# The skip term of a state-space scan, made on VectorE instead of TensorE

## The diff under test

The diagonal matrices and the eight skip matmul instructions per tile are gone; the head products now start the accumulation in their bank. VectorE multiplies the tile of `xs` with the skip factors of the heads into `y_off` (`skipped`), one tile ahead of its use, and `scale_inter` becomes one fused multiply-add per head, from PSUM, onto that. The skip factors travel as a third row of `rows8`.

```diff
-                for c in range(INNER // P):
-                    dve.tensor_scalar(skip_diag[:, c, :], ident, skip_w_s[:, c:c + 1], None, ALU.mult).then_inc(s_diag.sem, 1)
...
+            def skipped(g, t):
+
+                if g and t == 0:
+                    dve.wait_ge(t_yg.sem, t_yg.of(g - 1))
+                    dve.wait_ge(s_sumsq.sem, s_sumsq.of(g - 1))
+                dve.wait_ge(s_xs.sem, s_xs.of(g, t + 1))
+                dve.tensor_tensor(per_head(y_off[:, t, :]), per_head(xs[:, t, :]), heads(rows8_s[:, 2, :]),
+                                  ALU.mult).then_inc(s_skip.sem, 1)
+
             def scale_inter(g, t):
                 dve.wait_ge(m_off.sem, m_off.of(g, 2 * t + 2))
+                dve.wait_ge(s_skip.sem, s_skip.of(g, t + 1))
                 if t == 0:
                     dve.wait_ge(s_ecum.sem, s_ecum.of(g))
...
-                for half in range(2):
-                    mine = slice(half * HALF, (half + 1) * HALF)
-                    dve.tensor_tensor(per_head(y_off[:, t, :])[:, mine, :], half_heads(half_bank(A[half:half + 1], t % 2)),
-                                      e_cum[:, t, mine].unsqueeze(2).to_broadcast([P, HALF, HEAD]),
-                                      ALU.mult).then_inc(s_yoff.sem, 1)
+                for h in range(HEADS):
+                    mine = y_off[:, t, h * HEAD:(h + 1) * HEAD]
+                    from_state = half_bank(A[h // HALF:h // HALF + 1], t % 2)[:, h % HALF * HEAD:(h % HALF + 1) * HEAD]
+                    dve.scalar_tensor_tensor(out=mine, in0=from_state, scalar=e_cum[:, t, h:h + 1], in1=mine,
+                                             op0=ALU.mult, op1=ALU.add).then_inc(s_yoff.sem, 1)
...
             def scan(g):
                 scan_start(g)
+                skipped(g, 0)
                 for t in range(TILES):
                     masked_decay(g, t)
                     next_state(g, t)
                     scale_inter(g, t)
+                    if t + 1 < TILES:
+                        skipped(g, t + 1)
                     if t:
                         add_inter(g, t - 1)
...
-            def skip(g, t):
+            def heads_out(g, t):
                 if g and t == 0:
                     pe.wait_ge(s_hm.sem, s_hm.of(g - 1))
-                if g == 0 and t == 0:
-                    pe.wait_ge(s_diag.sem, s_diag.of(0))
                 if t >= 2:
                     pe.wait_ge(s_ysum.sem, s_ysum.of(g, t - 1))
-
-                for c in range(INNER // P):
-                    pe.matmul(B[t % 2][:, c * P:(c + 1) * P], conv[:, c, t * P:(t + 1) * P],
-                              skip_diag[:, c, :], start=(c == 0), stop=False)
-
-            def heads_out(g, t):
                 pe.wait_ge(s_m.sem, s_m.of(g, t + 1))
                 pe.wait_ge(s_xdt.sem, s_xdt.of(g, t + 1))
                 for h in range(HEADS):
                     ins = pe.matmul(B[t % 2][:, h * HEAD:(h + 1) * HEAD], m_s[:, t, h, :],
-                                    xdt[:, t, h * HEAD:(h + 1) * HEAD], start=False, stop=(h == HEADS - 1))
+                                    xdt[:, t, h * HEAD:(h + 1) * HEAD], start=(h == 0), stop=(h == HEADS - 1))
                 ins.then_inc(m_y.sem, 1)
```

More of the change, by code:

```diff
@@ L102, in turn, with decoder_layer @@
         return i * (self.per * self.unit) + (k + self.ahead) * self.unit
-def decoder_layer(nc, x, cst, picks, lnwb, w_in, conv_w, conv_b, rows8, skip_w, norm_w, w_out, ctx_in, ctx_t,
+def decoder_layer(nc, x, cst, picks, lnwb, w_in, conv_w, conv_b, rows8, norm_w, w_out, ctx_in, ctx_t,
                   gate_t, gate_b, w_main, w_tail, ws1, ws3, ws2, out):
@@ L140, in decoder_layer @@
         conv_b_s = sb("conv_b_s", [P, CB])
-        rows8_s = sb("rows8_s", [P, 2, HEADS])
+        rows8_s = sb("rows8_s", [P, 3, HEADS])
         neg_a = sb("neg_a", [P, HEADS])
-        skip_w_s = sb("skip_w_s", [P, INNER // P])
-        skip_diag = sb("skip_diag", [P, INNER // P, P])
         norm_w_s = sb("norm_w_s", [P, INNER // P])
@@ L256, in decoder_layer @@
         s_w_in = signal("s_w_in", 1, 16)
-        s_weights = signal("s_weights", 6, 16)
+        s_weights = signal("s_weights", 5, 16)
         s_shared = signal("s_shared", 5, 16)
@@ L302, in decoder_layer @@
         s_ecum = signal("s_ecum", 4)
-        s_diag = signal("s_diag", INNER // P)
         s_xdec = signal("s_xdec", TILES)
@@ L315, in decoder_layer @@
         s_state = signal("s_state", TILES + 1)
-        s_yoff = signal("s_yoff", 2 * TILES)
+        s_yoff = signal("s_yoff", TILES * HEADS)
+        s_skip = signal("s_skip", TILES)
         s_ysum = signal("s_ysum", TILES)
@@ L514, in _ @@
             sp.dma_start(w_in_s[:], w_in).then_inc(s_w_in.sem, 16)
-            for dst, src in ((pick_s, picks), (skip_w_s, skip_w), (norm_w_s, norm_w), (w_out_s, w_out), (gate_s, gate_t),
+            for dst, src in ((pick_s, picks), (norm_w_s, norm_w), (w_out_s, w_out), (gate_s, gate_t),
                              (gate_b_s, gate_b)):
@@ L1283, in next_state @@
                 dve.tensor_tensor(state[:, t + 1, :], C[1][:, 0:WIDE], state[:, t + 1, :], ALU.add).then_inc(s_state.sem, 1)
+            def skipped(g, t):
[5 more added lines that the diff above has]
+                                  ALU.mult).then_inc(s_skip.sem, 1)
             def scale_inter(g, t):
                 dve.wait_ge(m_off.sem, m_off.of(g, 2 * t + 2))
+                dve.wait_ge(s_skip.sem, s_skip.of(g, t + 1))
                 if t == 0:
                     dve.wait_ge(s_ecum.sem, s_ecum.of(g))
[L1289 to L1292, removed]
-                for half in range(2):
-                    mine = slice(half * HALF, (half + 1) * HALF)
-                    dve.tensor_tensor(per_head(y_off[:, t, :])[:, mine, :], half_heads(half_bank(A[half:half + 1], t % 2)),
-                                      e_cum[:, t, mine].unsqueeze(2).to_broadcast([P, HALF, HEAD]),
-                                      ALU.mult).then_inc(s_yoff.sem, 1)
+                for h in range(HEADS):
[3 more added lines that the diff above has]
+                                             op0=ALU.mult, op1=ALU.add).then_inc(s_yoff.sem, 1)
             def add_inter(g, t):
                 dve.wait_ge(m_y.sem, m_y.of(g, t + 1))
-                dve.wait_ge(s_yoff.sem, s_yoff.of(g, 2 * t + 2))
+                dve.wait_ge(s_yoff.sem, s_yoff.of(g, HEADS * (t + 1)))
                 dve.tensor_tensor(yg[:, t, :], B[t % 2][:], y_off[:, t, :], ALU.add).then_inc(s_ysum.sem, 1)
@@ L1750, in inter @@
                 if t:
-                    pe.wait_ge(s_yoff.sem, s_yoff.of(g, 2 * t))
+                    pe.wait_ge(s_yoff.sem, s_yoff.of(g, HEADS * t))
                 for half, c_rows in enumerate((c_t[:, t * P:(t + 1) * P], conv[STATE:P, CB - 1, t * P:(t + 1) * P])):
@@ L1792, in scan @@
                     new_state(g, t)
-                    skip(g, t)
                     if t + 2 < TILES:
@@ L2041, in finale @@
                 turn_yg(g, 1)
-                skip(g, 3)
                 order_full()
@@ L2141 @@
         "conv_b": on_partitions(L0_attn_conv_b),
-        "rows8": lay(np.broadcast_to(np.stack([np.asarray(L0_attn_dt_bias), np.asarray(L0_attn_A_log)])[None],
-                                     (P, 2, HEADS))),
-        "skip_w": on_partitions(np.repeat(np.asarray(L0_attn_D_skip), HEAD)),
+        "rows8": lay(np.broadcast_to(np.stack([np.asarray(a) for a in (L0_attn_dt_bias, L0_attn_A_log, L0_attn_D_skip)])[None],
+                                     (P, 3, HEADS))),
         "norm_w": on_partitions(L0_attn_norm_w),
```

## The program it belongs to

```python
Y_diag = einsum('bcln,bcsn,bhcls,bcshp->bclhp', Cq, Bq, Lmat, X)      # within a chunk
Y_off  = einsum('bcln,bchpn,bhcl->bclhp', Cq, prev, exp(A_cum))       # from the state before it
y = Y_diag + Y_off
...
y = y + D_skip[:, None] * xs        # the skip term: 8 heads of 64 channels, one factor per head
```

## Where the time went without the edit

| | before |
|---|---|
| median of 3 runs | 484.03 us (477.89 to 490.37) |
| profiled execution, its own time | 475.85 us |
| its span | 474.0 us |
| TensorE busy, matmuls | 406.6 us (86%) |
| VectorE busy | 274.6 us (58%) |
| ScalarE busy | 214.2 us (45%) |
| GpSimd busy | 226.3 us (48%) |
| mean granted TensorE clock | 0.911 |
| TensorE in the chain that ended last | 60% |
| skip matmuls, busy | 22.1 us, 128 instructions |

### Its profile

One profiled execution on the slowest core, in us unless ns is written; L12 is line 12 of the kernel. 1 busy time (PEld: TensorE's weight loads), 2 busy tenths in 40 slices (PEclk: granted clock), 3 DMA queues, 4 the chain that ended last, 5 costly groups with the idle time before them and its releaser, 6 DMA issues.

```text
span 474.0 us, 8112 instructions
## 1 busy us (share of the span) xinstructions
PE 406.6 (86%) x2164; PEld 284.1 (60%) x2164; DVE 274.6 (58%) x934; ACT 214.2 (45%) x579; POOL 226.3 (48%) x238
## 2 busy tenths in 40 slices
PE   0988999899899989989998988999689989999800
PEld 0346777654686755458775545788575567777600
DVE  3686646679953577896448578764636233444400
ACT  1557835574943556586264565823213103323200
POOL 3221651130344566735355375976657764553630
PEclk9996899999799989988999899799659999999955
DMA  8502370590101125010010001001920669998235
GB/s 255 175 1 70 132 268 2 186 306 12 28 1 44 57 77 179 3 25 1 1 47 2 1 5 28 0 3 47 294 76 4 161 169 284 261 279 253 71 65 114
DMA packets 37077, 47.25 MB, mean 100 GB/s; under 512 B 10183, under 2 KB 31988, under 8 KB 36560
## 3 DMA queue, kind: packets, MB, share of 16 engines
q1 hardware_dynamic: 28416, 42.38, 28.4%
q0 software_dynamic: 8624, 4.43, 5.5%
HBM read 29.07 MB, written 36.16 MB: 138 GB/s over the span
## 4 chain that ended last, share of the span: by engine, by line
PE 60%; DVE 13%; ACT 7%; issue 5%; DMA 4%; POOL 3%; SPq 3%; POOLq 0%; DVEq 0%; ACTq 0%
PE bank L1975 8%; PE bank L1782 6%; PE bank L1662 5%; PE bank L1933 4%; PE bank L1775 4%; PE bank L1675 4%; PE bank L1987 3%; PE bank L1817 3%; PE bank L1986 2%; PE bank L1635 2%; PE bank L1763 2%; PE bank L1963 2%; PE bank L1741 2%; ACT m_s L946 2%; DMA y_off<-expert_rows 2%
## 5 line engine op out<-in xcount | busy, mean ns | idle before, releaser
L716 POOL DMA_INDIRECT expert_rows<-xf,slot_i x96 | 100.6, 1048 | 34.5 <-issue 26.7
L1158 DVE SCALAR_TENSOR_TENSOR conv<-raw,conv_w_s,conv 128x512 f32<-128x512 f32 x60 | 44.7, 750 | 14.2 <-ACT conv L895 12.8
L727 POOL TENSOR_TENSOR xdec<-xdt,e_end 128x512 f32<-128x512 f32 x15 | 21.7, 1445 | 53.4 <-issue 34.2
L1675 PE MATMUL bank<-xnt,w_in_s 128*128 128x512 f32 x80 | 40.6, 648 | 1.0 <-ACT xnt L876 1.0
L946 ACT ACTIVATE m_s<-bank,cum 128x128 f32<-128x128 f32 x128 | 35.0, 398 | 8.2 <-PE bank L1741 8.0
L734 POOL TENSOR_TENSOR y_off<-y_off,zs 128x512 f32<-128x512 f32 x12 | 18.9, 1573 | 35.0 <-DVE y_off L1302 35.0
L1782 PEld LDWEIGHTS bank<-xdt,m_s 128*128 128x128 f32 x256 | 31.3, 197 | 0.3
L1782 PE MATMUL bank<-xdt,m_s 128*128 128x64 f32 x256 | 31.5, 277 | 0.0
L1817 PE MATMUL bank<-w_out_s,yg_t 128*128 128x256 f32 x128 | 29.8, 380 | 0.0
L1662 PE MATMUL bank<-w_in_s,xnt 128*128 128x512 f32 x64 | 28.5, 595 | 1.2 <-ACT zs L883 1.2
L1043 ACT ACTIVATE xdec<-bank 128x256 f32<-128x256 f32 x28 | 10.8, 385 | 41.4 <-PE bank L1963 41.3
(11 more groups left out here) (218 smaller groups left out, 903.9 us busy)
## 6 DMA issues: line engine op xcount, KB each, us to landing
m_s<-w_main SPq DMA_DIRECT2D x16, 496.0 KB, 4.0
expert_rows<-blank SPq DMA_DIRECT2D x8, 642.0 KB, 4.8
y_off<-expert_rows SPq DMA_DIRECT2D x22, 160.5 KB, 4.1
expert_rows<-blank SPq DMA_DIRECT2D x4, 802.5 KB, 9.4
raw<-w_main SPq DMA_DIRECT2D x6, 496.0 KB, 4.1
conv<-w_main SPq DMA_DIRECT2D x6, 496.0 KB, 3.4
x_s<-x SPq DMA_DIRECT2D x4, 512.0 KB, 4.6
out<-o_s SPq DMA_DIRECT2D x4, 512.0 KB, 2.9
```

The costliest lines, as they stand in the source:

```text
L716: pool.indirect_dma_start(out=rows_dram, out_offset=bass.IndirectOffsetOnAxis(ap=slot_i[:, b, t, k:k + 1], axis=0), in_=xf[:, b, t, :], in ...
L1158: dve.scalar_tensor_tensor(out=conv[:, c, :], in0=raw[:, c, j:j + GROUP], scalar=conv_w_s[:, c, j:j + 1], in1=conv[:, c, :], op0=ALU.mult, ...
L1675: ins = pe.matmul(DD[c % 2][:], w_in_s[:, k, INNER + c * P:INNER + (c + 1) * P], xnt[:, k, :], start=(k == 0), stop=(k == KD - 1))
```

## Timing with the edit

New time over old: 1.039, so slower.

The kernel got slower: 493.86 us (493.51 to 495.76, 4 runs) against 480.96 us (473.65 to 490.37, 4 runs) for the kernel before beside it, ratio 1.039, 95% interval 1.030 to 1.048. Of the 18 runs of the kernel before in this document, five took 484 to 490 us, with a granted clock of 0.897 to 0.904 where it is on record, and the others 473 to 479 us; every ratio here compares the faster kind alone. The forecast was 483 us within 476 to 490, so the time lies outside the range. The profiled execution took 495.76 us, its span 493.9 us, with a mean granted clock of 0.865 (0.911 before).

What follows compares the result with a forecast made beforehand. The prediction took TensorE to bound the scan, VectorE at a group's start. Middle groups' gains and losses in the first and last groups made -5 + 1 = -4 us, the clock +3, sum -1: 483 us, range 476 to 490.

Steps and rivals of the forecast that it cites:

- What bounds the kernel in the scan (TensorE, but at a group's start VectorE): In the scan TensorE sets the pace, except at a group's start, where VectorE works through its inputs without a break.
- The price of VectorE's work: Per tile, one product of 0.94 us and eight operations of about 1.2 us replace two of 0.74 us: 22 us more.
- 0.4 us of delay for the head products of the first tile: First tile of a scan: the mask product ends 0.94 us later, so head matmuls start some 0.4 us later.
- Each of the later tiles in the middle groups gives back about 1.1 us: Tiles two to four, two middle groups: VectorE has room; 3 us a group gained, less 0.4.
- The clock term: Idle TensorE in first tiles may keep the lower clock: about 2 us a group, 8 if all; +3 us taken.
- 0.5 us and about 2 more if the clock was lost: First group's scan: no gain and 0.5 us lost, plus about 2 us a group if the lower clock level stays.
- The sum: Whole kernel: -5 + 1 = -4 us from the work, +3 us for the clock, together -1 us, giving 483 us.
- The way to slower that the forecast had named: Low clock outlasts all four first tiles; small operations take 0.2 us or more, VectorE pacing first and last groups: about 493 us.
- All slower outcomes together: Whole kernel slower by over 2%: chance 0.15, against 0.75 for within 2% and 0.10 for faster by over 2%.
- the 2.01 us of skip become idle: First tile of a scan: TensorE's 2.01 us of removed skip matmuls become idle time, as head matmuls await VectorE's mask product.
- VectorE as the rival cause: Theory tested in the experiments: the 22.8 us that VectorE got make TensorE wait; no chance was given.

## Review

### Why the prediction was wrong

**The main cause.** Most of the loss, about 14 us of some 18 by the ratios, is TensorE's clock in and after the first tile of each scan, and not work on any engine. The skip matmuls of the first tile filled the time in which TensorE would have waited for ScalarE's relu and VectorE's mask product. With those eight instructions per group left out of the kernel before, and VectorE's work as it was, the kernel took 489.9 us, 3.1% more than the kernel before it. With all of the change in place, and three useless matmuls of 128x512 put where they had stood, it took 480.0 us instead of 493.9, and the head products of the first tile took 1.95 to 1.97 us instead of 3.65.

**What bounds the kernel in the scan (TensorE, but at a group's start VectorE): right for the later tiles, wrong for the start.** TensorE was busy 28.2 of 31.8 us in the first scan after the change, VectorE 22.0. At the start of the third scan the chain that ended last ran through ScalarE's relu and exponential for 5.28 of the 7.35 us ahead of the head products, and VectorE's mask product held it for the last microsecond only.

**The price of VectorE's work: right in sum by luck, wrong in a part.** Forecast were 0.94 us for the product and 1.2 us for the eight multiply-adds, 22 us in all; measured were 0.92 and 1.61 us. The eight took more than the small operations that they were priced by: 0.20 us each, not 0.155. By these prices the new operations come to some 29 us more; VectorE's whole grew by 22.8 us only because its 16 mask products fell from 22.8 to 19.4 us, and other work by about 2 us, which the forecast did not have. Its 0.4 us of delay for the head products of the first tile was right in the third group (0.37 us). The Trainium skill, page "VectorE: DVE Perf Modes", section "The TRN2 errata — SBUF-src ops pay a fixed extra latency per instruction", says that with SBUF sources many small tiles pay a fixed latency each where a large one pays it once. The trace points the same way without testing it: 512 columns took 0.74 us in two operations before and 1.61 us in eight after, but the two kinds of operation differ and both read PSUM as well.

**"Each of the later tiles in the middle groups gives back about 1.1 us": right for two tiles of three.** In the third group the third and fourth tile took 0.9 us less each, counted from the end of the tile ahead. The second tile lost 2.2 us instead, since it ran at the lower level.

**The clock term: this is the step that failed.** The forecast named the mechanism, an idle TensorE in the first tile that stays at the lower level, priced it at about 2 us a group if it happened, and took a little under half, 3 us in all. It cost about 14 us, since it happened in all four groups and lasted much longer than the first tile. By the granted clock of the four scan stretches (0.84, 0.88, 0.88, 0.89 before; 0.55, 0.77, 0.73, 0.73 after), the missing share (length times what the clock lacks of 1) grew from 14.3 to 39.9 us. At a level of 0.50 that is about 51 us more at 1.2 GHz, and up to half of it, 26 us, is lost where TensorE sets the pace; both are estimates from those rows. The scans grew from 113.9 to 131.0 us. Worst is the first group, which has no shared-expert matmuls in its scan: there the lower level held through all four tiles, 31.8 us against 24.3, where the forecast had 0.5 us and about 2 more if the clock was lost. The last group lost 6.2 us up to its store. Between the first and the second scan the clock cost another 3.7 us: the changed kernel took 58.3 us there with the same 228 matmul instructions, the kernel before 54.6, and the granted clock was 0.92 where it had been 1.00. The six experiments follow the same order there: 54.6 us at 1.00, 56.3 at 0.97 (twice), and 58.6 to 58.8 at 0.92 to 0.93 (three times).

The sum started from 484.03 us. From the 475.8 us to which the ratio is taken it would have given about 475, so in the sum's own terms the miss is about 19 us and not the 11 us between 483 and 493.9.

The Trainium skill, page "TensorE: Matmul & The Clock Gate", section "What's actually happening", says that the lower level is the default and that activity releases it. The trace agrees as to the first half: after short waits of 0.4 to 1.0 us in the first group's first tile the clock was down at 0.50. As to the second, a stretch of the first group does not bear it out: TensorE was busy 24.48 of 26 us there by the profile, and the granted clock was 0.50 all the while.

The way to slower that the forecast had named, the low clock outlasting the first tile in all four groups with small operations of 0.2 us each, for 493 us, is nearly what came (493.9 us). All slower outcomes together had been given 15%. The agreement is in part luck: that way had VectorE pace the first and last groups, and VectorE was busy 22.0 of 31.8 and 28.7 of 37.5 us there. The forecast did have the 2.01 us of skip become idle, but by VectorE's mask product alone; the waits for ScalarE, which the skip matmuls had covered, were not in it. TensorE's row picks may overwrite a bank only when ScalarE's relu has read it, and in the third group after the change three such waits of 0.40 to 0.42 us stood where there had been one of 0.38. They are there without VectorE's new work too, and the clock was lost there all the same (488.8 us with the skip left out on both engines).

**VectorE as the rival cause: a smaller part.** Taking the skip away on both engines, with no new work for VectorE, gave 488.8 us, and the change is that program with VectorE's work added, 493.9 us: about 5 us, most of it in the last group's scan (33.2 and 37.5 us). With the clock restored by useless matmuls TensorE waited 2.43 us for VectorE at the end of the first scan and 0.25, 0.42 and 0.94 us in the last, 4.0 us in all. Adding VectorE's work to an untouched TensorE gave 476.7 us in one run, no more than the kernel before, and 486 to 489 us in three, which is no longer than the kernel before took in some of its own runs. Whether VectorE's later mask product can cost the clock by itself is therefore not shown.

**What stays open.** What lowers the clock between the first and the second scan in some programs and not in others was not found; with the skip left out in the first tiles alone the stretch was as before. Why the useless matmuls of 128x128 raised the clock in the first group and not in the others was not settled either: in the first TensorE ran its first tile without a wait, in the others with waits of 0.16 to 0.63 us, but no run changed the waits alone. The useless matmuls of 128x512 were wider and also took longer (2.84 us in the third group, where the narrow ones took 2.08), and these two were not told apart.

### What to carry to other kernels

Before taking matmuls off TensorE, look at what it would do in their place: if the answer is waiting, and the granted clock there is at the lower level, the work was paying for the clock, and its price is what everything behind it costs at half speed. Price that over the whole stretch until the clock is back, read from the rows at either level, and not over the one tile in which the wait lies. If such work must go, try a few wide matmuls without use in the gap; here three per group brought the kernel from 493.9 to 480.0 us.

### What the runs showed of the hardware that was not expected

- From 50 to 76 us, in the scan of the first group after the change, TensorE was busy 24.48 of 26 us and the mean granted clock was 0.50.
- Two kinds of useless work in the same place ended differently. In the last three groups eight instructions of 128x128 left the head products at 3.65 us, three matmuls of 128x512 (six instructions) had them at 1.95 to 1.97 us.
- Taking work off one engine made the kernel slower: eight matmul instructions per group left out in the first tile, some 2 us each time, cost 3.1%, and all 128 left out with VectorE's work as it was cost 2.6%.
